# Attention rounds in four slots: paired products over four row strips, maxima two rounds ahead, and the product with V placed ahead of the long use of the work bank

## The chip, the cores and the metric

The kernel runs on one core of one Trainium2 chip. The metric is the device time of one execution in microseconds (us). A core has five engines that run beside each other: TensorE (PE in the profile; its weight loads are PEld), VectorE (DVE), ScalarE (ACT), GpSimd (POOL) and SyncE (SP, which here only starts transfers). Each engine works through its own instructions in order and waits on semaphores for the others.

## The reference

Four layers on x of shape (32, 256, 128), all in float32: attention a, a mixture of experts, attention b, the mixture again (with the same weights).

```python
x = x + attn_a(layernorm(x))      # 16 heads of 8, causal
x = x + moe(layernorm(x))         # 8 experts, the best 2 of each token
x = x + attn_b(layernorm(x))      # 16 heads of 8, causal, window of 128
x = x + moe(layernorm(x))

# attention, for each batch of 256 tokens
scores = q @ k.T * 8 ** -0.5 + mask        # in attn_a, q is mixed by W_cross, shift_weights and gate
y = softmax(scores) @ v @ Wo.T             # attn_a also has biases bq, bk, bv, bo
# moe
out = sum over the 2 chosen experts of p * (gelu(x @ wg + bg) * (x @ w1 + b1)) @ w2 + b2
```

## The kernel before, in words

x stays on chip as 64 tiles of 128 tokens, two tiles to a batch. The four layers are four stages, one after the other. In an attention stage one **round** treats one of the 32 batches, and each engine has a function `step(b, ...)` that writes its work for round b by hand. The rounds are pipelined: while round b forms its probabilities, the row maxima of batch b+1 are found, q, k and v of batch b+1 and b+2 are made, and batches b-1 to b-4 are normalised, projected, added to x and routed to experts.

The 16 heads stand as four groups u = 0 to 3 (row strips of 32 partitions) by four heads j. A `stack_round` copies q and k, each split into a high and a low float32r part, into `q_stack` and `k_stack`, so that a product over 24 rows of one strip is a product at nearly full float32 precision. Each group u is scored twice:

- `max_round(n, u)` writes masked scores with the query in the partition into `ps_scores1` (three PSUM banks), and `row_max` on VectorE reduces them to negated row maxima (`negmax`): one reduction over bank 0 (the 128x128 blocks on one side, here "near") and one over banks 1 and 2 ("wide").
- `score_round(b, u)` writes the transposed scores into `ps_scores0`. The maxima, brought to two extra rows of the strip by `negmax_round`, `copy_negmaxT` and four small transfers on the SP queue, enter as part of the product. ScalarE takes the exponential into `probs`, and `pv_round` multiplies by V into `ps_o`.

Each of these rounds first adds the mask with bf16 products against the identity (`mask`) and then makes eight strip products (four wide of 256 columns, four near of 128). The four uses of `stack_round` per batch alternate between the bank `ps_work` (q, copied out by ScalarE) and bank 0 of `ps_scores1` (k, copied out by VectorE). `ps_work` is also the one bank for transposes, q/k, v, heads and the output projection, so these follow each other by a chain of waits (`free`). Between the attention work lies the routing of the next stage: VectorE's chains `variance`, `route_norm`, `route_z`, `compare`, `choose`, `place`, `stage_rows`, TensorE's `xrT_round`, `logits_round`, `counts_round`, and on ScalarE a square root, for which the tables are swapped twice in each round. GpSimd scatters the rows of a batch with four indirect transfers. The loop holds two rounds; the first and the last rounds are written out.

## Time and profile before

| what | value |
|---|---|
| median of 3 runs (lowest to highest) | 2578.18 us (2575.02 to 2584.71) |
| the profiled execution: its time / its span | 2576.92 us / 2573.9 us |
| mean granted TensorE clock | 0.938 of full speed |
| busy: PE, PEld, DVE, ACT, POOL | 86%, 63%, 69%, 51%, 28% |

The span runs from the first to the last instruction; the 3.0 us around it are launch and end. All rows are from this one execution. Shares over the whole span are means over four stages: the two attention stages take the stretches from about 27 to 870 us and from about 1302 to 2140 us, and the two mixtures lie behind them. A clock of 1.00 is TensorE's 2.4 GHz, 0.50 is 1.2 GHz.

### The profile page before, as it was taken

Reading aid. Unit: us, or ns where it says so; the run is one execution under the profiler, and the core shown is the slowest. Engines: PE = TensorE matmul, PEld = TensorE weight load, DVE = VectorE, ACT = ScalarE, POOL = GpSimd, SP = SyncE. Lnnn points to the kernel's source line nnn. Section 1 sums busy time; section 2 is a strip of 40 time slices with the busy share of each in tenths; the row PEclk is TensorE's granted clock in tenths of the full one; section 3 lists DMA queues with packets and bytes.
Section 4 is the critical chain, followed back from the end, with each engine's and each line's share of the span. In section 5 each row is a group of like instructions: output and inputs, shape, how many; then the busy total and the mean of one; then the engine's idle time right before and its main releaser. Section 6 shows DMA issues by size and latency. Waiting matters only on the chain.

```text
span 2573.9 us, 58100 instructions
## 1 busy us (share of the span) xinstructions
PE 2215.4 (86%) x19238; PEld 1632.5 (63%) x19238; DVE 1766.6 (69%) x5065; ACT 1318.2 (51%) x2156; POOL 722.0 (28%) x735
## 2 busy tenths in 40 slices
PE   3999999999899499999559999999999984999991
PEld 2555555555555399999535555555555544999991
DVE  4467677777776577777655677777677766777773
ACT  1455555555554356666314555555555553666660
POOL 0001111111111346666510111111111113666664
PEclk9999999999998599999759999999999996999995
DMA  3000000000000167776610000000000004677667
GB/s 92 2 7 14 10 14 12 11 13 10 14 14 11 55 226 233 230 227 229 185 43 3 11 10 13 10 14 13 10 13 10 15 15 132 233 232 231 226 227 204
DMA packets 127770, 210.63 MB, mean 82 GB/s; under 512 B 16599, under 2 KB 98136, under 8 KB 127320
## 3 DMA queue, kind: packets, MB, share of 16 engines
q1 hardware_dynamic: 110040, 172.74, 21.0%
q0 software_dynamic: 17408, 35.95, 4.1%
q10 hardware_dynamic: 256, 1.07, 0.2%
q8 instruction: 41, 0.67, 0.1%
q14 instruction: 25, 0.20, 0.0%
HBM read 167.49 MB, written 42.24 MB: 81 GB/s over the span
## 4 chain that ended last, share of the span: by engine, by line
PE 38%; DVE 22%; issue 21%; POOL 13%; DMA 2%; DVEq 1%; SPq 1%; ACT 1%; POOLq 0%; ACTq 0%
POOL y_by_token L561 9%; DVE negmax L939 7%; PE ps_scores L1300 5%; PE ps_scores L1333 4%; PE ps_scores L1305 4%; POOL probs L556 3%; DVE negmax L937 3%; PE ps_scores L1350 3%; PE ps_scores L1335 2%; PE ps_work L1290 2%; PE ps_scores L1309 2%; PE ps_work L1242 2%; PE ps_o L1371 1%; PE ps_scores L1262 1%; PE ps_scores L1352 1%
## 5 line engine op out<-in xcount | busy, mean ns | idle before, releaser
L532 POOL DMA_INDIRECT x_by_slot<-rows,slot_now x256 | 247.2, 966 | 1491.3 <-DVE rows L1087 1429.1
L637 ACT ACTIVATE probs<-ps_scores 128x1536 f32<-128x1536 f32 x256 | 372.0, 1453 | 84.9 <-PE ps_scores L1352 84.3
L561 POOL DMA_INDIRECT y_by_token<-probs,y_row x288 | 338.8, 1176 | 164.6 <-POOL probs L556 117.2
L601 ACT ACTIVATE gelu<-ps_scores,w 128x256 f32<-128x256 f32 x576 | 242.0, 471 | 245.5 <-PE ps_scores L1176 244.4
L836 DVE SCALAR_TENSOR_TENSOR probs<-ps_scores,w,gelu 128x256 f32<-128x256 f32 x576 | 252.3, 479 | 154.1 <-ACT gelu L601 154.0
L937 DVE TENSOR_REDUCE negmax<-ps_scores 128x4 f32<-128x512 f32 x256 | 177.1, 692 | 258.3 <-PE ps_scores L1335 258.2
L1174 PE MATMUL ps_scores<-moe_hi 128*128 128x256 f32 x1152 | 350.5, 304 | 4.0 <-DVE moe_lo L859 4.0
L1176 PE MATMUL ps_scores<-moe_hi,moe_lo 128*128 128x256 f32 x1152 | 326.5, 283 | 0.0
L1175 PE MATMUL ps_scores<-moe_lo,moe_hi 128*128 128x256 f32 x1152 | 326.2, 283 | 0.0
L939 DVE TENSOR_REDUCE negmax<-ps_scores 128x4 f32<-128x1024 f32 x256 | 310.9, 1215 | 0.0
L1185 PE MATMUL ps_scores<-w,probs 128*128 128x128 f32 x2304 | 304.5, 275 | 2.0 <-DVE probs L836 2.0
L1185 PEld LDWEIGHTS ps_scores<-w,probs 128*128 128x128 f32 x2304 | 282.8, 192 | 2.5 <-DVE probs L836 2.4
L1174 PEld LDWEIGHTS ps_scores<-moe_hi 128*128 128x128 f32 x1152 | 221.0, 192 | 4.8 <-DVE moe_lo L859 4.8
L1175 PEld LDWEIGHTS ps_scores<-moe_lo,moe_hi 128*128 128x128 f32 x1152 | 221.2, 192 | 0.0
L1176 PEld LDWEIGHTS ps_scores<-moe_hi,moe_lo 128*128 128x128 f32 x1152 | 220.5, 191 | 0.0
L1333 PEld LDWEIGHTS ps_scores<-k_stack,q_stack 24*128 24x128 f32 x1024 | 143.3, 193 | 87.1 <-issue 87.1
L1333 PE MATMUL ps_scores<-k_stack,q_stack 24*128 24x256 f32 x1024 | 197.0, 313 | 0.0
L854 DVE TENSOR_TENSOR moe_lo<-w,moe_hi 128x1024 fp32r<-128x1024 f32 x144 | 176.6, 1226 | 27.9 <-ACT moe_hi L590 19.7
L1350 PEld LDWEIGHTS ps_scores<-q_stack,k_stack 26*128 26x128 f32 x1024 | 140.8, 190 | 84.2 <-issue 84.2
L1350 PE MATMUL ps_scores<-q_stack,k_stack 26*128 26x256 f32 x1024 | 194.0, 309 | 0.0
L1335 PE MATMUL ps_scores<-k_stack,q_stack 24*128 24x128 f32 x1024 | 176.7, 293 | 0.0
L1352 PE MATMUL ps_scores<-q_stack,k_stack 26*128 26x128 f32 x1024 | 174.1, 290 | 0.0
(205 smaller groups left out, 4582.6 us busy)
## 6 DMA issues: line engine op xcount, KB each, us to landing
w<-in_experts SPq DMA_DIRECT2D x144, 836.0 KB, 4.3
x_slots<-x_by_slot SPq DMA_DIRECT2D x144, 130.0 KB, 4.3
w<-y_by_token SPq DMA_DIRECT2D x64, 256.0 KB, 3.8
y_by_token<-probs,y_row POOLq DMA_INDIRECT x288, 3.2
q_stack<-negmaxT SPq DMA_DIRECT2D x256, 8.0 KB
x_by_slot<-rows,slot_now POOLq DMA_INDIRECT x256, 2.3
out<-x SPq DMA_DIRECT2D x4, 1024.0 KB, 9.7
x_by_slot<-in_no_rows ACTq DMA_DIRECT2D x8, 130.0 KB, 3.4
```

The costliest lines, as they stand in the source:

```text
L532: pool.indirect_dma_start(out=x_by_slot, in_=rows[:, par, j, c, :], in_offset=None, out_offset=bass.IndirectOffsetOnAxis(ap=slot_now[:, pa ...
L561: pool.indirect_dma_start(out=y_by_token, in_=y[:, par, s_, :], in_offset=None, out_offset=bass.IndirectOffsetOnAxis(ap=y_row[:, par, s_:s ...
L637: nc.scalar.activation(probs[:, u % 2, :], scores, ACT.Exp).then_inc(a.exp, 1)
L836: last = nc.vector.scalar_tensor_tensor(hid[:, par % 2, c, :], ps_up(c), w[:, par, B_UP + c:B_UP + c + 1], gelu[:, c, :], ALU.add, ALU.mult)
L937: nc.vector.tensor_reduce(negmax[:, 0, u ^ 1, :], ps[:, 0, :].rearrange("p (j k) -> p j k", j=G), AX.X, ALU.max, negate=True)
L939: nc.vector.tensor_reduce(negmax[:, 1, u, :], ps[:, 1:3, :].rearrange("p a (j k) -> p (a j) k", j=2), AX.X, ALU.max, negate=True).then_inc ...
L1174: mm(out_c, w_hi[:, par % 2, cols], hi, start=True, stop=False)
L1175: mm(out_c, w_hi[:, par % 2, cols], lo, start=False, stop=False)
L1176: last = mm(out_c, w_lo[:, par % 2, cols], hi, start=False, stop=True)
L1185: last = mm(ps_y[par % 2][:, s_, :], hid[:, par % 2, c, s_ * P:(s_ + 1) * P], w[:, par, W_DOWN + c * D:W_DOWN + (c + 1) * D], start=(c == ...
L1333: last = mm(ps[:, 1 + j // 2, (j % 2) * S:(j % 2) * S + S], q_stack[wide, par, j, P:S], k_stack[wide, par, j, :], start=False, stop=True, ...
L1350: last = mm(ps[:, 1 + j // 2, (j % 2) * S:(j % 2) * S + S], k_stack[wide, par, j, 0:P], q_stack[wide, par, j, :], start=False, stop=True, ...
```

## The change

A round is now four slots of one shape, and the loop holds four rounds (`SPAN = 4`).

- `pair_round(b, u)` replaces `max_round` and `score_round`. It masks both tiles and then issues their products interleaved, one after the other on four different strips. The maxima are two slots further ahead: slots 0 and 1 find those of groups 2 and 3 of batch b+1, slots 2 and 3 those of groups 0 and 1 of batch b+2. `row_max` signals after its near and after its wide reduction.
- `stack_round` is called twice per batch instead of four times. The selection is over strips of 32 rows, and consecutive products go to two strips and two banks (`ps_work` and bank 0 of `ps_scores1`). ScalarE copies all four results (`copy_stacks`); VectorE's copies of k are gone. The rounding to float32r parts moves from ScalarE to VectorE, which now reads an SBUF copy of q and k (`split_qk`).
- `pv_round` is one piece, and both halves of the heads collect in the two columns of `ps_o`: one `copy_pv`, one `heads_round` and one `normalise` per batch instead of two. In each slot `pv_round` stands ahead of `stack_round` or `qk_round`.
- The addition to x moves from VectorE to GpSimd, behind a copy by ScalarE (`copy_y`); the routing's square root and reciprocal become one `pow` on GpSimd, and ScalarE's table swaps are gone. Logits and counts share 64 columns of bank 0 and are copied out by ScalarE (`copy_lc`).
- The bias bo of attention a enters as three bf16 parts through one 128-row product. Some setup is added (reordered Wk, bk and Wq, the parts of bo).
- The prologue is two steps deeper and the tail one step.

```diff
-                def max_round(n, u, par):
...
-                def score_round(b, u, par):
...
+                def pair_round(b, u, k):
+                    n, r, kn = (b + 1, u ^ 2, (k + 1) % SPAN) if u < 2 else (b + 2, u ^ 2, (k + 2) % SPAN)
+                    maxima, scores = ps_scores[1], ps_scores[0]
...
+                    for j in range(G):
+                        wide, near = (1 + j // 2, slice((j % 2) * S, (j % 2) * S + S)), slice(j * P, (j + 1) * P)
+                        if live(n):
+                            at = strip(r, SPLIT)
+                            to_max = mm(maxima[:, wide[0], wide[1]], q_stack[at, kn, j, P:S], k_stack[at, kn, j, :],
+                                        start=False, stop=True, skip_group_check=True)
+                        if live(b):
+                            at = strip(u, SPLIT + NEG_MAX_ROWS)
+                            to_exp = mm(scores[:, wide[0], wide[1]], k_stack[at, k, j, 0:P], q_stack[at, k, j, :],
+                                        start=False, stop=True, skip_group_check=True)
...
+                def bank_0_free(b, slot):
...
+                    if slot == 2 and live(b + 2):
+                        pe.wait_ge(a.max, 8 * b + 17)
...
+                def stack_round(n, i, free):
+                    wait(free)
+                    pe.wait_ge(a.qk_split, 2 * n + 2)
+                    bank_0_free(n - 2, i)
+                    for what in range(2):
+                        for kind, part in enumerate((qk_hi, qk_lo)):
+                            for odd, ps in enumerate((ps_work, ps_k)):
+                                g = 2 * i + odd
+                                strip = slice(g * ROWS, (g + 1) * ROWS)
+                                last = mm(ps[:, what, :], sel[strip, 2 * what + kind, g, :], part[strip, what, :],
+                                          start=(kind == 0), stop=(kind == 1))
...
+                def step(b, k, free):
+                    free = (a.o, 2 * b - 2) if live(b - 2) else free
+                    pair_round(b, 0, k)
+                    if live(b - 2):
+                        free = oT_round(b - 2, (k - 2) % 2, free)
+                    if live(b - 1):
+                        pv_round(b - 1, 3, (k - 1) % 2)
+                    if live(b + 2):
+                        free = stack_round(b + 2, 0, free)
+                    pair_round(b, 1, k)
+                    if live(b - 2):
+                        free = y_round(b - 2, free)
                     if live(b):
+                        pv_round(b, 0, k % 2)
+                    if live(b + 2):
+                        free = stack_round(b + 2, 1, free)
+                    pair_round(b, 2, k)
+                    if live(b + 4):
+                        free = xnT_round(b + 4, k, free)
+                    if live(b + 1) or e and (live(b - 3) or live(b - 4)):
+                        bank_0_free(b, 2)
+                    if e and live(b - 3):
+                        logits_round(b - 3)
+                    if e and live(b - 4):
+                        counts_round(b - 4)
+                    if live(b + 1):
+                        negmax_round(b + 1)
+                    if live(b):
+                        pv_round(b, 1, k % 2)
+                    if live(b + 3):
+                        free = qk_round(b + 3, (k + 3) % SPAN, free)
+                    pair_round(b, 3, k)
+                    if live(b + 1):
+                        free = v_round(b + 1, (k + 1) % SPAN, free)
+                    if e and live(b - 2):
+                        bank_0_free(b, 3)
+                        xrT_round(b - 2)
+                    if live(b):
+                        pv_round(b, 2, k % 2)
                     if live(b - 1):
+                        free = heads_round(b - 1, free)
+                    return free
...
+                def split_qk(n):
+                    dve.wait_ge(a.qk, n + 1)
+                    if later(n):
+                        dve.wait_ge(a.stack_ps, 2 * n)
+                    nc.vector.tensor_copy(qk_hi[:], qk[:]).then_inc(a.qk_split, 1)
+                    dve.wait_ge(a.qk_split, 2 * n + 1)
+                    nc.vector.tensor_tensor(qk_lo[:], qk[:], qk_hi[:].bitcast(F32), ALU.subtract
+                                            ).then_inc(a.qk_split, 1)
...
+                def add_to_x(b):
+                    pool.wait_ge(a.y, b + 1)
+                    pool.sem_inc(s_turns, 1)
+                    pair = bass.ds(2 * b, QT)
+                    pool.tensor_tensor(x[:, pair, :], x[:, pair, :], y_att[:], ALU.add).then_inc(a.x, 1)
+                def root(r):
+                    pool.wait_ge(e.var, VAR_STEPS * r + VAR_STEPS - 1)
+                    pool.tensor_tensor(root_now[:], var[:], minus_half[:], ALU.pow).then_inc(e.var, 1)
```

**TensorE, the scores.** Before, in the loop of attention a, one group of scores and then one group of maxima (the operands `window_kq` and `causal` are the masks of scores and of maxima; `q_stack,k_stack` are scores, `k_stack,q_stack` maxima):

```order
L1371 MATMUL ps_o<-probs,v 32x128 x4
L1300 MATMUL ps_scores<-window_kq,ident_bf 128x512
L1309 MATMUL ps_scores<-window_kq,ident_bf 128x2x128 x2
L1350 MATMUL ps_scores<-q_stack,k_stack 128x256
L1352 MATMUL ps_scores<-q_stack,k_stack 128x128
...
L1300 MATMUL ps_scores<-causal,ident_bf 128x512
L1309 MATMUL ps_scores<-causal,ident_bf 128x2x128 x2
L1333 MATMUL ps_scores<-k_stack,q_stack 128x256
L1335 MATMUL ps_scores<-k_stack,q_stack 128x128
```

Now, slot 0 of the same loop (L1431 and L1439 are maxima, L1435 and L1443 scores; the four rows come four times):

```order
L1399 MATMUL ps_scores<-causal,ident_bf 128x2x128 x2
L1399 MATMUL ps_scores<-window_kq,ident_bf 128x2x128 x2
L1386 MATMUL ps_scores<-window_kq,ident_bf 128x512
L1386 MATMUL ps_scores<-causal,ident_bf 128x512
L1431 MATMUL ps_scores<-qk_stack 128x256
L1435 MATMUL ps_scores<-qk_stack 128x256
L1439 MATMUL ps_scores<-qk_stack 128x128
L1443 MATMUL ps_scores<-qk_stack 128x128
...
L1367 MATMUL ps_work<-ident,o 128x128 x2
L1464 MATMUL ps_o<-probs,v 32x256 x4
L1467 MATMUL ps_o<-probs,v 32x128 x4
L1347 MATMUL ps_work<-qk_hi,sel 128x256
```

Two mask-and-product blocks with other work between them have become one block, and both halves of the product with V stand between it and the stack.

**VectorE, from the probabilities' sums to the slots.** Before, in the loop, from the normalising of one half to the copy of k:

```order
L969 RECIPROCAL rden<-ps_scores 128x16
L972 TENSOR_TENSOR o<-ps_scores,rden 128x2x64
...
L980 TENSOR_TENSOR x<-x,ps_work 128x256
L1004 BN_STATS stats<-x 128x6
...
L1062 TENSOR_REDUCE chosen_p<-chosen_p 128x4
...
L952 TENSOR_SCALAR k_stack<-ps_scores,ones_rows 128x512
L1071 TENSOR_TENSOR pos<-ps_scores,next_slot 128x16
```

Now, the whole of slot 3:

```order
L1011 TENSOR_REDUCE negmax<-ps_scores 128x4
L1013 TENSOR_REDUCE negmax<-ps_scores 128x4
...
L1039 RECIPROCAL rden<-ps_work 128x32
...
L1041 TENSOR_TENSOR o<-ps_work,rden 128x256
L1021 CAST qk_hi<-qk 128x512
L1023 TENSOR_TENSOR qk_lo<-qk,qk_hi 128x512
L1132 TENSOR_TENSOR pos<-lc,next_slot 128x16
...
L1138 TENSOR_REDUCE slot_f<-chosen_pos 128x4
```

The addition to x and the copy of k have left VectorE; the cast `qk_hi` is new there, and one `normalise` over 32 sums stands where there were two over 16.

**VectorE, slot 1 now**, from the last maxima of batch b+1 to the first of batch b+2 (`choose` and `variance` stood behind the normalising before):

```order
L1011 TENSOR_REDUCE negmax<-ps_scores 128x4
L1013 TENSOR_REDUCE negmax<-ps_scores 128x4
...
L1028 CAST negmax_hi<-negmax 128x32
...
L1113 TENSOR_TENSOR tie<-tie,earlier 128x128
...
L1123 TENSOR_REDUCE chosen_p<-chosen_p 128x4
...
L1065 BN_STATS stats<-x 128x6
...
L1073 TENSOR_SCALAR var<-mean_var 128x2
L1007 ISA
```

The two longest routing chains now stand behind each other in one slot, ahead of the maxima of the next batch.

## Rows read from the trace of the kernel before

**Rows 1.** Windows: us, busy us (count) of PE, PEld, DVE, ACT, POOL, clock, DMA.

```profile
141.40:796.50 655.10, 596.05 (x5553) 382.43 (x5551) 471.76 (x1448) 365.21 (x535) 100.01 (x104) 0.98 0.04 12
1374.30:2085.00 710.70, 654.85 (x5873) 387.44 (x5871) 504.76 (x1538) 393.37 (x574) 99.84 (x104) 1.00 0.04 11
804.00:828.00 24.00, 22.98 (x141) 13.42 (x145) 11.79 (x30) 9.09 (x11) 3.84 (x4) 0.53 0.04 12
```

**Rows 2.** Line L667, once per round, in each attention stage: first and last start.

```profile
L667 ACT CAST negmaxT<-ps_scores x32: 362/362/364, 61.0 to 830.5; 32x256 fp32r<-32x256 f32 x32
L667 ACT CAST negmaxT<-ps_scores x32: 362/362/367, 1335.8 to 2101.6; 32x256 fp32r<-32x256 f32 x32
```

**Rows 3.** Timeline of PE, stage a: start us, duration, engine, line, names.

```profile
401.17 0.66 PE L1275 MATMUL ps_work<-ident,pv 128*128 128x128 f32 x4
401.76 0.64 PE L1368 MATMUL ps_o<-probs,v 128*32 128x256 f32 x8
...
402.55 0.39 PE L1300 MATMUL ps_scores<-window_kq,ident_bf 128*128 128x512 bf16 x1
...
403.09 0.38 PE L1350 MATMUL ps_scores<-q_stack,k_stack 26*128 26x256 f32 x1
...
403.31 0.28 PE L1350 MATMUL ps_scores<-q_stack,k_stack 26*128 26x256 f32 x1
403.37 0.27 PE L1352 MATMUL ps_scores<-q_stack,k_stack 26*128 26x128 f32 x1
403.43 0.27 PE L1350 MATMUL ps_scores<-q_stack,k_stack 26*128 26x256 f32 x1
...
403.77 0.39 PE L1380 MATMUL ps_scores<-ident,negmax 128*32 128x128 f32 x2
404.00 0.60 PE L1275 MATMUL ps_scores<-ident,pv 128*128 128x128 f32 x4
...
407.64 0.39 PE L1262 MATMUL ps_work<-qk_hi,sel 128*128 128x256 f32 x1
...
408.31 0.43 PE L1371 MATMUL ps_o<-probs,v 128*32 128x128 f32 x8
...
410.88 0.51 PE L1401 MATMUL ps_scores<-router,xrT 128*128 128x8 f32 x4
...
419.79 0.70 PE L1235 MATMUL ps_work<-xnT,wq_t 128*128 128x256 f32 x2
...
420.85 0.64 PE L1368 MATMUL ps_o<-probs,v 128*32 128x256 f32 x8
```

**Rows 4.** Timeline of PE, stage b: one group of scores.

```profile
1506.11 0.39 PE L1300 MATMUL ps_scores<-window_kq,ident_bf 128*128 128x512 bf16 x1
...
1506.86 0.38 PE L1350 MATMUL ps_scores<-q_stack,k_stack 26*128 26x256 f32 x1
```

**Rows 5.** Timeline of DVE in the same round of stage a.

```profile
401.36 0.69 DVE L937 TENSOR_REDUCE negmax<-ps_scores 128x4 f32<-128x512 f32 x1 [0.64 <-PE ps_scores L1335]
...
403.22 0.18 DVE L957 CAST negmax_hi<-negmax 128x32 fp32r<-128x32 f32 x1
...
403.63 0.25 DVE L969 RECIPROCAL rden<-ps_work 128x16 f32<-128x16 f32 x1
...
407.73 0.49 DVE L1004 BATCH_NORM_STATS2 stats<-x 128x6 f32 x2
...
410.46 0.19 DVE L1062 TENSOR_REDUCE chosen_p<-chosen_p 128x4 f32<-128x32 f32 x1
```

**Rows 6.** Groups by line: count, busy us, mean ns, idle time before.

```profile
L854 DVE TENSOR_TENSOR moe_lo<-w,moe_hi 128x1024 fp32r<-128x1024 f32 x144 | 176.6, 1226 | 27.9 <-ACT moe_hi L590 19.7
...
L952 DVE TENSOR_SCALAR k_stack<-ps_scores,ones_rows 128x512 fp32r<-128x512 f32 x128 | 96.2, 751 | 93.5 <-PE ps_scores L1263 86.5
...
L556 POOL TENSOR_TENSOR probs<-probs,y_prob 128x256 f32<-128x256 f32 x144 | 87.7, 609 | 150.7 <-DVE probs L847 150.5
```

**Rows 7.** Line L889, DVE beside additions on POOL: ns min/median/max.

```profile
L889 DVE TENSOR_TENSOR x<-x,w x32: 678/693/1747, 1268.8 to 2560.7; 128x512 f32 x32
```

644 lines of the change are left out of this document (305 added, 339 removed).

## The prediction, made before the changed kernel ran

> **What bounds the kernel now.** I read the windows of the two attention stages first, because the change touches nothing else in the loops. TensorE is busy 596.05 of 655.10 us in stage a and 654.85 of 710.70 in stage b, 91% and 92%; VectorE is at 72% and 71%, ScalarE at 56% and 55%, GpSimd at 15% [rows 1]. Then the line that runs once per round: from its first to its last start it takes 769.5 us in stage a and 765.8 in stage b, with 31 rounds between, so a round costs 24.8 and 24.7 us [rows 2]. Of that TensorE works 22.6 us and VectorE 0.72 x 24.8 = 17.9. TensorE is the bound, and a change that only moved waits could win at most 2 us per round. What matters is how much TensorE time goes away, and whether VectorE and the hand-overs then hold the round.
>
> **TensorE: what goes away.** One group of scores takes from 402.55 to 403.77, 1.22 us: mask 0.54, products 0.68 [rows 3]. A wide product starts 0.12 us after the wide one before it (403.31, 403.43), and the near one on another strip starts between them at 403.37 and costs nothing extra. The first step takes 0.22 instead of 0.12, so the switch from the full-height mask to the strips costs 0.10. So two strips work side by side. For four strips no row exists. Lower bound: the four run together, and 16 products take the 0.68 that eight take. Upper bound: each takes its 0.06 start spacing, 16 x 0.06 + 0.2 = 1.16. The nearest row, a near product hidden behind the wide one of another strip, speaks for the lower, and I take 0.68. A pair is then 0.54 + 0.54 - 0.10 + 0.68 = 1.66 us in stage a. In stage b a mask takes 0.75 (1506.11 to 1506.86) [rows 4], and a pair 0.75 + 0.75 - 0.10 + 0.66 = 2.06. Against 2 x 1.22 each pair saves 0.78, four of them 3.1 us per round.
>
> A stack use takes 0.67 (407.64 to 408.31) for four products 0.12 apart [rows 3]. Four uses become two of eight products, and if two strips run together a use stays at 0.67: 1.3 saved. One of the two heads rounds (0.59, from 401.17 to 401.76) goes. TensorE falls from 22.6 to about 22.6 - 3.1 - 1.3 - 0.6 = 17.6 us. The bias product of stage a gets shorter too; I leave it out, since the round is set elsewhere, as the next part shows.
>
> **The round after, slot by slot.** I follow the start of the near reduction of `row_max` from slot to slot, always by the later of what TensorE and VectorE need. A `row_max` takes 1.86 (401.36 to 403.22) and its near half 0.69 [rows 5]. For hand-overs I choose 0.1 after VectorE and 0.2 after TensorE (products end when the next row starts at 401.17, the reduction starts at 401.36) [rows 3, 5].
>
> - Slot 0 to 1 is a ring through the maxima tile: 1.86 + 0.1 + pair 1.66 + 0.2 = 3.8 (b: 4.2). VectorE's other work here (`compare`, `norm`) is behind it, and so are 0.79 for V (401.76 to 402.55) and 0.67 for the stack.
> - Slot 1 to 2 is VectorE's: `row_max` 1.86, `split_negmax` 0.41 (403.22 to 403.63), `variance` and `choose` 2.92 (407.73 to 410.46 plus 0.19) [rows 5], 0.1 of gap: 5.3. TensorE waits here.
> - Slot 2 to 3: `bank_0_free` holds TensorE until the near reduction is done, 0.69 + 0.1. Behind that wait stand logits and counts 0.6 (the logits row is 0.51), `negmax_round` 0.23 (403.77 to 404.00), V 0.79, q and k 1.06 (419.79 to 420.85) [rows 3], then the pair 1.66 and 0.2: 5.3 (b: 5.7). This is the new wait of the change: TensorE's whole slot queues behind one reduction that itself started late.
> - Slot 3 to 0: near 0.69 + 0.1, `xrT_round` 0.23 (two transposes, as in `negmax_round`), V 0.79, heads 0.59, 0.2, and only then VectorE can normalise. Two operations on the double shape: the reciprocal row is 0.25 for half [rows 5], the product lies between that and 0.75 of L952, together 0.8. `split_qk`: the low part is L854 on half its columns, about 0.65; the cast has no row, its bounds are 0.18 (a small cast, L957) [rows 5] and 0.75 (L952, 512 columns) [rows 6], I take 0.5; with the wait between them 1.2. `place` is four small dependent operations, each like L1062's 0.19, 0.8. Sum 5.4.
>
> A round is 3.8 + 5.3 + 5.3 + 5.4 = 19.8 us in stage a and 20.6 in stage b. TensorE's 17.6 fits in it, at 85 to 89% busy. Over 31 rounds: 769.5 - 31 x 19.8 = 155.7 and 765.8 - 31 x 20.6 = 127.2, together 283 us.
>
> **What costs nothing, and under which cover.** ScalarE loses its table swaps and one copy of heads and gains copies of k, y and logits; at 56% of 24.8 it works 13.9 us, under 19.8. The addition on GpSimd costs about the 0.61 of L556 [rows 6] and is needed only by `variance`, late in slot 1. The `pow` has no row; below nothing it cannot be, and above I take L556's 0.61; it lies under the `row_max` of slot 2, 1.86, and would show only beyond that. The four transfers of the maxima follow `copy_negmaxT` in slot 2 and are needed a slot later, over 5 us. The deeper prologue and tail and the added setup have no rows of their own; some ten small operations like L957's 0.18 per setup and one sparse round of tail per stage, I charge 8 us for all, with bounds 0 and 25.
>
> At one place the trace warns. The same addition on VectorE takes 0.69 us as a median and 1.75 at most while GpSimd adds beside it [rows 7]. The Trainium skill's page "SBUF — State Buffer", section "Who interferes with whom", says that a VectorE instruction with two SBUF inputs contends with a GpSimd instruction that reads SBUF, that a copy in a two-port mode contends too, and that the later one blocks; by that rule the new addition meets only PSUM reductions and costs nothing if it lands under `row_max`. From the rows: if the addition lands on `choose` instead, VectorE loses up to 0.61 in slot 1, 62 x 0.61 = 38 us. I take 0.
>
> **Sum.** 2576.92 (profiled, 1.3 under the median of the runs) - 283 + 8 = 2302 us.
>
> **Rivals.**
> 1. *Four strips do not run together.* Pairs cost 0.48 more. Slots 0 and 2 pass it on, slots 1 and 3 hide it behind VectorE: 62 x 0.96 = 60 us, 2362. For it: no row shows more than two strips. Against it: the hidden near product.
> 2. *Waits take more back.* Every slot is now a ring over two or three engines with little slack, where before TensorE ran ahead. If each slot loses 0.6 us more (the contention above, ScalarE's stack copies coming late for `bank_0_read`, the heads coming late for `normalise`), a round is 22.2 and the time 2302 + 62 x 2.4 = 2451. For it: four places where one late item holds a whole queue. Against it: I have already charged the later of two engines in each slot.
> 3. *The clock, slower than before.* From 804 to 828 us TensorE was granted 0.53 though it was busy 22.98 of 24.00 us, while the stage's mean was 0.98 [rows 1]. If the new waits bring the lower level about often, TensorE's 17.6 us become 35.2 and set the round, 15.4 over 19.8. The gain of 275 us is gone after 275 / 15.4 = 18 of 62 rounds; with 25 such rounds the time is 2687. For it: TensorE now waits in slots 1 and 2 in every round. Against it: stage b had waits too, at 92% busy, and stayed at 1.00 [rows 1].
> 4. *The change moves only waits and frees no TensorE time* (strips serial in pairs and stacks alike, VectorE's slots longer than summed): within 0.5% of before. Against it: the heads and mask switches alone go.
>
> **How the numbers follow.** The forecast, 2302 with its own range 2235 to 2340 (the cast and hand-overs shorter or longer, 25 to 60 us), has 0.47. Rival 1, alone or with part of 2, up to 2400, has 0.23. Rival 2 beyond 2400 has 0.18, half of it under 2455. Rival 3 above 2590 has 0.07, rival 4 0.02, and below 2235 lies 0.03. So 2235 to 2455 holds 0.79. Faster by over 0.5% (what a measurement of this kernel can tell from no change, 13 us): 0.47 + 0.23 + 0.18 + 0.03 = 0.91; the same 0.02; slower 0.07.
>
> **What would show it.** In the changed profile: the spacing of L667's successor near 19.8 and 20.6 us, with slot 0 the shortest; 16 strip products in 0.7 us (1.2 for rival 1); TensorE waiting on `negmax` ahead of the logits; VectorE waiting on the heads ahead of the reciprocal; the cast near 0.5 and the addition on GpSimd near 0.6; a clock near 1.00 in both stages. The mixtures should stand where they were, at about the same length. Wrong would make it: a clock near 0.5 over many rounds, a wait on ScalarE's stack copies ahead of the near mask, or VectorE's busy time over 17 us per round.

## The result, and the profile after

The changed kernel takes 2442.19 us, the median of 4 runs (2440.5 to 2444.83), against 2578.18: a ratio of 0.947, 95% interval 0.945 to 0.9491. It is faster by 136 us, where 276 were forecast. The profiled execution took 2441.85 us, its span is 2438.7 us.

First the windows of the two attention stages, the same two views as [rows 1 and 2]. The columns are the stretch, its length, busy us (count) of PE, PEld, DVE, ACT and POOL, the clock and the DMA share.

```profile
172.10:749.20 577.10, 484.11 (x5026) 299.35 (x5029) 395.69 (x1242) 285.53 (x475) 130.48 (x146) 0.84 0.05 14
1388.30:1941.90 553.60, 468.40 (x5000) 272.61 (x4996) 396.93 (x1241) 283.99 (x475) 129.97 (x146) 0.94 0.04 14
```

TensorE fell from 91 and 92% busy to 84 and 85%, and its granted clock from 0.98 and 1.00 to 0.84 and 0.94. The work that L667 did is now at L707, still once per round:

```profile
L707 ACT CAST negmaxT<-ps_scores x64: 346/350/362, 71.2 to 1958.8; 32x256 fp32r<-32x256 f32 x64
```

Split by stage with the starts of the same line in the timeline (765.9 is the last of stage a, 1283.1 the first of stage b), the span divides like this:

| us | before | after | difference | forecast |
|---|---|---|---|---|
| to the first L667 / L707 | 61.0 | 71.2 | +10.2 | |
| 31 rounds of stage a | 769.5 | 694.7 | -74.8 | -155.7 |
| between the stages | 505.3 | 517.2 | +11.9 | |
| 31 rounds of stage b | 765.8 | 675.7 | -90.1 | -127.2 |
| to the end of the span | 472.3 | 479.9 | +7.6 | |
| the three outer pieces | | | +29.7 | +8 |

So the miss of 140 us is 81 in stage a, 37 in stage b and 22 in the deeper prologue and tail; each mixture takes 350 us from its first to its last product (L1174 before, L1230 now), as before. Here is one round of stage b at the full clock, the starts of the near reduction (L1011) and of the work around it on VectorE (start us, duration, engine, line, operation; in brackets the idle time before it and what ended it):

```profile
1432.89 0.69 DVE L1011 TENSOR_REDUCE negmax<-ps_scores 128x4 f32<-128x512 f32 x1 [1.88 <-PE ps_scores L1439]
...
1435.49 0.36 DVE L1039 RECIPROCAL rden<-ps_work 128x32 f32<-128x32 f32 x1 [0.77 <-PE ps_work L1358]
1435.88 0.42 DVE L1041 TENSOR_TENSOR o<-ps_work,rden 128x256 f32<-128x256 f32 x1
1436.22 0.42 DVE L1021 CAST qk_hi<-qk 128x512 fp32r<-128x512 f32 x1
1436.67 0.69 DVE L1023 TENSOR_TENSOR qk_lo<-qk,qk_hi 128x512 fp32r<-128x512 f32 x1
...
1438.01 0.69 DVE L1011 TENSOR_REDUCE negmax<-ps_scores 128x4 f32<-128x512 f32 x1
...
1442.07 0.69 DVE L1011 TENSOR_REDUCE negmax<-ps_scores 128x4 f32<-128x512 f32 x1 [0.59 <-PE ps_scores L1439]
...
1447.82 0.69 DVE L1011 TENSOR_REDUCE negmax<-ps_scores 128x4 f32<-128x512 f32 x1 [0.40 <-PE ps_scores L1439]
...
1453.37 0.69 DVE L1011 TENSOR_REDUCE negmax<-ps_scores 128x4 f32<-128x512 f32 x1 [1.87 <-PE ps_scores L1439]
```

Slot 3 to 0 took 5.12 us (forecast 5.4), 0 to 1 4.06 (4.2), 1 to 2 5.75 (5.3), 2 to 3 5.55 (5.7). Their sum is 20.5 us where 20.6 was forecast. The steady round at the full clock is as long as the prediction has it. What the prediction lacks are the rounds that are not like this one.

The pair that ends ahead of 1432.89, on TensorE, first and last products of the four strips:

```profile
1432.10 0.38 PE L1431 MATMUL ps_scores<-qk_stack 24*128 24x256 f32 x1
1432.10 0.38 PE L1435 MATMUL ps_scores<-qk_stack 26*128 26x256 f32 x1
1432.10 0.32 PE L1439 MATMUL ps_scores<-qk_stack 24*128 24x128 f32 x1
1432.11 0.32 PE L1443 MATMUL ps_scores<-qk_stack 26*128 26x128 f32 x1
...
1432.56 0.28 PE L1431 MATMUL ps_scores<-qk_stack 24*128 24x256 f32 x1
1432.77 0.71 PE L1332 MATMUL ps_work<-wv_t,xnT 128*128 128x128 f32 x4
```

Four strips start within 0.01 us, and all 16 products are through in 0.67 us (1432.10 to 1432.77): rival 1 is out.

Now the idle time of TensorE that no slot of the forecast had. The waits of TensorE in the window of stage a (line waited at, releaser: us in total, times, longest), and the row of one of them in stage b with what ScalarE does meanwhile:

```profile
PE ps_scores L1399 <- ACT qk_stack L696: 39.8, 25, 1.7
PE ps_work L1347 <- DVE negmax L1011: 17.1, 21, 1.1
PE ps_scores L1487 <- DVE negmax L1011: 11.6, 25, 0.9
PE ps_scores L1399 <- issue: 10.3, 4, 2.8
```

```profile
1442.70 0.37 ACT L727 COPY y_att<-ps_work 128x256 f32<-128x256 f32 x1 [1.23 <-PE ps_work L1379]
1442.97 1.46 ACT L672 ACTIVATE probs<-ps_scores 128x1536 f32<-128x1536 f32 x1
1444.31 0.69 ACT L694 ACTIVATE qk_stack<-ps_scores,ones_rows 128x512 fp32r<-128x512 f32 x1
1444.88 0.70 ACT L696 ACTIVATE qk_stack<-ps_work,ones_rows 128x512 fp32r<-128x512 f32 x1
```

```profile
1443.85 0.27 PE L1347 MATMUL ps_scores<-qk_lo,sel 32*128 32x256 f32 x1
1445.64 0.60 PE L1395 MATMUL ps_scores<-window,ident_bf 128*128 128x512 bf16 x2 [1.52 <-ACT qk_stack L696]
```

In slot 2 `pair_round` waits for the second stack copy ahead of its first mask, though only the strip products read the stack. The products of that stack end at about 1444.12; the two copies of ScalarE stand behind the copy of y and the exponentials and end at 1445.58. TensorE idles 1.52 us with 1.4 us of masks behind the wait that do not read the stack. In stage a the same piece is 1.67 us, and this is what stands behind it:

```profile
256.30 0.39 PE L1399 MATMUL ps_scores<-causal,ident_bf 128*128 128x256 bf16 x2 [1.67 <-ACT qk_stack L696]
256.53 0.44 PE L1399 MATMUL ps_scores<-window_kq,ident_bf 128*128 128x256 bf16 x2
256.76 0.63 PE L1386 MATMUL ps_scores<-window_kq,ident_bf 128*128 128x512 bf16 x1
```

```profile
250.00:255.00 5.00, 4.24 (x59) 2.74 (x55) 4.44 (x14) 3.45 (x6) 0.74 (x1) 1.00 0.00 0
255.00:256.00 1.00, 0.00 (x0) 0.00 (x0) 0.90 (x5) 1.00 (x3) 0.00 (x0) 1.00 0.03 8
256.00:257.00 1.00, 0.70 (x5) 0.56 (x6) 0.65 (x5) 0.17 (x1) 0.00 (x0) 0.86 0.00 0
257.00:258.00 1.00, 1.00 (x6) 0.25 (x8) 0.74 (x4) 0.00 (x0) 0.00 (x0) 0.50 0.00 0
258.00:264.00 6.00, 5.72 (x47) 3.68 (x48) 3.85 (x14) 2.19 (x4) 1.36 (x2) 0.50 0.02 5
264.00:270.00 6.00, 5.84 (x52) 3.52 (x51) 1.82 (x2) 2.71 (x6) 3.26 (x4) 0.75 0.14 47
```

The clock column (the third from the right) falls from 1.00, which is 2.4 GHz, to 0.50, 1.2 GHz, right behind the idle piece, and comes back some 10 us later; the mask rows go from 0.39 to 0.63 us. Such falls, of 3 to 10 us, come in most rounds of stage a. The kernel before had no idle piece of this size there: in the windows of [rows 1] TensorE never stood idle for more than 0.8 us at a time, in either stage. The longest wait of stage a is this one (us in total, times, longest):

```profile
PE ps_scores L1413 <- DVE chosen_bf L1056: 17.1, 22, 0.8
```

I count low-clock time as twice the missing share, added up over stretches of 5 us: before it was 54 us in the 31 rounds of stage a and 22 in those of stage b, after it is 209 and 93.

In stage b about half of it has another source: 44 of the 93 us lie in the four falls that come with the following pauses. Four times, once per jump back of the loop that now holds four rounds, VectorE stands still without waiting for anything that the profile shows, and TensorE stands idle behind it:

```profile
1633.00 0.19 DVE L1138 TENSOR_REDUCE slot_f<-chosen_pos 128x4 f32<-128x32 f32 x1
1636.38 0.69 DVE L1011 TENSOR_REDUCE negmax<-ps_scores 128x4 f32<-128x512 f32 x1 [3.19 <-issue]
...
1637.12 0.58 PE L1347 MATMUL ps_work<-qk_hi,sel 32*128 32x256 f32 x1 [3.43 <-DVE negmax L1011]
```

```profile
1633.00:1636.00 3.00, 0.69 (x16) 0.26 (x8) 0.18 (x1) 1.66 (x2) 0.00 (x0) 0.95 0.01 3
1636.00:1640.00 4.00, 2.88 (x13) 1.55 (x14) 3.16 (x9) 1.61 (x3) 0.00 (x0) 0.50 0.01 2
...
1655.00:1660.00 5.00, 4.84 (x40) 3.06 (x40) 1.32 (x3) 1.47 (x5) 3.48 (x4) 0.88 0.14 47
```

These pauses are 3.03 to 3.23 us in stage b (1547.95, 1636.38, 1732.20, 1824.41). In stage a TensorE has them itself, 2.44 to 2.78 us, ahead of L1399 (the `issue` row above). The round that holds a pause is 27.6 to 28.0 us in stage a and 25.7 to 29.4 in stage b. The attention loops of before have no such pause. The queues that bring instructions carried more packets too (before q8 41 and q14 25):

```profile
q8 instruction: 96, 1.57, 0.3%
q14 instruction: 77, 0.63, 0.1%
```

The Trainium skill's page "Runtime: NRT & Kernel Launch", section "Instruction fetch mechanics", says that fetching ahead is sequential and that a taken branch whose target isn't held makes the engine wait until it is fetched. The pauses agree with that rule, and here they last 2.4 to 3.2 us. The packets alone do not tell a pause: with the loops written out they are 112 and 49, and no pause is left. What the clock adds to the pauses the experiments show in part.

### The profile page after: what moved, and what is told of

The parts are those of the page before. It is cut to its first block, busy times and chain, and to the rows that moved or that the text cites. A ratio compares the mean times of both kernels' runs of the same rounds, so it can differ in the third digit from the quotient of the medians.

```text
span 2438.7 us, 56634 instructions
## 1 busy us (share of the span) xinstructions
PE 1972.5 (81%) x18888; PEld 1461.7 (60%) x18888; DVE 1650.7 (68%) x4757; ACT 1173.9 (48%) x2094; POOL 818.4 (34%) x863
## 4 chain that ended last, share of the span: by engine, by line
PE 36%; issue 24%; POOL 15%; DVE 15%; ACT 6%; DMA 2%; DVEq 1%; POOLq 0%; SPq 0%; ACTq 0%
POOL y_by_token L596 10%; DVE negmax L1011 5%; PE ps_scores L1395 5%; PE ps_scores L1386 4%; PE ps_o L1464 4%; PE ps_scores L1431 4%; POOL probs L591 4%; DVE negmax L1013 3%; ACT probs L672 3%; PE ps_scores L1399 3%; PE ps_scores L1439 3%; PE ps_work L1325 2%; PE ps_scores L1487 2%; PE ps_work L1358 2%; ACT qk_stack L694 2%
## 5 line engine op out<-in xcount | busy, mean ns | idle before, releaser
L1011 DVE TENSOR_REDUCE negmax<-ps_scores 128x4 f32<-128x512 f32 x256 | 177.0, 691 | 351.7 <-PE ps_scores L1439 333.4
L1230 PE MATMUL ps_scores<-moe_hi 128*128 128x256 f32 x1152 | 350.4, 304 | 4.0 <-DVE moe_lo L918 4.0
L561 POOL TENSOR_TENSOR x<-x,y_att 128x256 f32 (+1 forms) x64 | 46.7, 730 | 758.9 <-ACT y_att L727 758.8
L1431 PEld LDWEIGHTS ps_scores<-qk_stack 24*128 24x128 f32 x1024 | 155.8, 210 | 130.3 <-issue 130.3
L1230 PEld LDWEIGHTS ps_scores<-moe_hi 128*128 128x128 f32 x1152 | 220.5, 191 | 4.8 <-DVE moe_lo L918 4.8
L1431 PE MATMUL ps_scores<-qk_stack 24*128 24x256 f32 x1024 | 212.5, 332 | 0.0
L1435 PE MATMUL ps_scores<-qk_stack 26*128 26x256 f32 x1024 | 208.8, 326 | 2.3 <-issue 2.3
L1439 PE MATMUL ps_scores<-qk_stack 24*128 24x128 f32 x1024 | 192.5, 312 | 0.0
L1443 PE MATMUL ps_scores<-qk_stack 26*128 26x128 f32 x1024 | 188.3, 306 | 0.0
```

The costliest lines, as they stand in the source:

```text
L1011: nc.vector.tensor_reduce(negmax[:, 0, u ^ 1, :], ps[:, 0, :].rearrange("p (j k) -> p j k", j=G), AX.X, ALU.max, negate=True).then_inc(a.m ...
L1230: mm(out_c, w_hi[:, par % 2, cols], hi, start=True, stop=False)
L1431: to_max = mm(maxima[:, wide[0], wide[1]], q_stack[at, kn, j, P:S], k_stack[at, kn, j, :], start=False, stop=True, skip_group_check=True)
L1439: to_max = mm(maxima[:, 0, near], q_stack[at, kn, j, 0:P], k_stack[at, kn, j, 0:P], start=False, stop=True, skip_group_check=True)
```

## The experiments

Each was timed beside the kernel before on the same chip, and its ratio is to that. The median of before lay between 2577.6 and 2580.4 us each time, so medians of different experiments are compared directly below. "a" and "b" are the 31 rounds of each stage, "low" the low-clock time in them, all in us of the profiled execution. That one is mostly within 10 us of the median; for vector_loop_of_two it is 15 us and for stack_before_v 23 us below it, so their stage columns flatter them.

| kernel | median us | ratio (95%) | a | b | low a | low b |
|---|---|---|---|---|---|---|
| the change | 2442.19 | 0.947 (0.945 to 0.9491) | 694.7 | 675.7 | 209 | 93 |
| late_stack_wait | 2395.78 | 0.9288 (0.9259 to 0.9317) | 675.0 | 668.4 | 182 | 107 |
| v_ahead_alone | 2419.15 | 0.9394 (0.9356 to 0.9432) | 694.1 | 652.2 | 263 | 78 |
| late_and_v_ahead | 2300.91 | 0.8929 (0.89 to 0.8959) | 616.9 | 620.0 | 106 | 49 |
| late_v_variance_loops | 2248.63 | 0.8719 (0.8692 to 0.8746) | 587.6 | 601.6 | 65 | 51 |
| vector_loop_of_two | 2440.13 | 0.9481 (0.945 to 0.9512) | 705.3 | 658.2 | 252 | 59 |
| loops_unrolled | 2354.63 | 0.9129 (0.9094 to 0.9163) | 657.4 | 629.9 | 183 | 19 |
| late_wait_filled | 2360.77 | 0.9166 (0.9137 to 0.9194) | 642.8 | 642.8 | 102 | 23 |
| late_wait_unrolled | 2339.16 | 0.9069 (0.9042 to 0.9095) | 631.4 | 646.4 | 112 | 88 |
| late_filled_unrolled | 2298.84 | 0.8904 (0.8864 to 0.8945) | 619.5 | 616.0 | 79 | 18 |
| stack_before_v | 2408.93 | 0.934 (0.9308 to 0.9372) | 657.1 | 660.0 | 137 | 49 |
| v_ahead_of_wait | 2222.03 | 0.8613 (0.8595 to 0.8632) | 572.5 | 586.8 | 44 | 12 |
| variance_later | 2179.44 | 0.8449 (0.8432 to 0.8466) | 557.0 | 569.9 | 10 | 9 |
| variance_later_filled | 2223.1 | 0.8627 (0.8606 to 0.8647) | 567.9 | 589.4 | 21 | 7 |
| strips_apart | 2354.88 | 0.9133 (0.911 to 0.9156) | 648.2 | 636.0 | 157 | 31 |
| before_loops_of_four | 2656.26 | 1.0292 (1.0259 to 1.0325) | 798.6 | 818.0 | 89 | 129 |

### late_stack_wait: the wait for the second stack copy behind the masks

```diff
                     if live(n):
                         bank_0_read(b, u)
                         mask_near(maxima, causal[:])
+                        if r == 0:
+                            pe.wait_ge(a.stack, 4 * n + 4)
```

(the same two lines are taken out ahead of the first mask)

> Of the changed kernel, only TensorE's wait for the second stack copy moves: it stood ahead of the first mask of the maxima in slot 2 (1.67 us of idle time in every round), it stands now ahead of the strip products, so that the masks run while ScalarE still copies. Theory A (the waits within a round, this one above all, let the granted clock fall in stage a in every round, and that is where most of the missing 140 us went): the idle piece shrinks to under 1 us, the low-clock time of stage a falls from 209 us to under 100, the time falls by 40 to 90 us, to 2350 to 2400. Theory B (the missing time is the stop at the loops' back edges, and the clock falls after those stops): a round gains at most the 0.4 us by which the masks start earlier, 25 us in all, the low-clock time stays above 180 us in stage a.

It gave 46 us, inside the range of theory A, but low-clock time in stage a fell only from 209 to 182 us, where theory A had under 100. The pauses at the jumps stayed, and most of the idle piece had only moved: TensorE's wait for the copy in stage a fell from 39.8 to 4.6 us, and its wait for the near reduction ahead of the logits rose from 11.6 to 40.8. The waits of late_stack_wait in stage a:

```profile
PE ps_scores L1487 <- DVE negmax L1011: 40.8, 25, 1.9
PE ps_scores L1431 <- ACT qk_stack L696: 4.6, 25, 0.2
```

### vector_loop_of_two: VectorE's loop as short as before

```diff
-                with dve.Fori(2, NB // SPAN - 1) as i:
-                    for k in range(SPAN):
-                        step(SPAN * i + k, k)
+                with dve.Fori(SPAN, NB // 2 - 2) as i:
+                    for k in range(2):
+                        step(2 * i + k, k)
```

> Of the changed kernel, only VectorE's attention loop is shortened from four rounds to two (its buffers alternate by two, so the work is the same). Theory B: the four pauses of 3.0 to 3.2 us of VectorE in stage b, one per turn of the loop, are pauses of its instruction supply at the jump back, and go; with them go the falls of the clock that follow them: rounds of 26 to 29 us become 20.5 to 22, 4 x 5 to 8 us = 20 to 32 us. Stage a, where it is TensorE that pauses 2.4 to 2.8 us at its own jump, stays. Theory A expects the 12 us of the pauses themselves and no more.

VectorE's pauses are gone, and stage b gained 17.5 us, but stage a lost 10.6 with more low clock, and the median moved by 2 us, less than the spread of its runs (2425.42 to 2450.53). The 20 to 32 us that were expected did not come. In stage a the pauses are TensorE's own, and stayed, as expected; that stage a would lose was not, and why it did stays open.

### loops_unrolled: no jump back on TensorE and VectorE

```diff
-                with pe.Fori(2, NB // SPAN - 1) as i:
-                    for k in range(SPAN):
-                        free = step(SPAN * i + k, k, free)
+                for b in range(2 * SPAN, NB - SPAN):
+                    free = step(b, b % SPAN, free)
```

(and the same on VectorE)

> Of the changed kernel, the attention loops of TensorE and VectorE are written out, without a jump back. Theory B: no pause of 2 us or more is left on either engine, the long rounds (27 to 29 us) are gone in both stages, and the time falls by 60 to 100 us; the low-clock time falls from 302 us to under 120 us. Theory A: 8 pauses x 2.5 to 3.2 us, 22 us, and about 20 more for the clock behind them; the falls of the clock once per round in stage a stay, the time is near 2400. A third possibility: straight code is fetched more slowly than it runs, and pauses come at other places; the time stays or rises.

88 us came off, as expected. No pause over 2 us is left, and the steady rounds of stage b are all 20.5 us: there 31 of them take 629.9 us where the forecast had 638.6. Stage a stays at 657.4 against 613.8, with 183 us of low clock and the wait for the stack copy as before, 38.4 us in 25 waits. Low-clock time of both stages fell from 302 to 202 us, where under 120 was expected: the pauses are not its only source.

### before_loops_of_four: the jump's price in the kernel before

```diff
-                with pe.Fori(2, NB // 2 - 2) as i:
-                    step(2 * i, 0)
-                    step(2 * i + 1, 1)
+                with pe.Fori(1, NB // 4 - 1) as i:
+                    for k in range(4):
+                        step(4 * i + k, k % 2)
```

(and the same on VectorE)

> Of the kernel before, only the attention loops of TensorE and VectorE hold four rounds instead of two; every instruction of a round is the same. If a long loop body is what makes the engines pause at the jump back, pauses of 2 to 3 us appear once in four rounds here too, 10 to 12 jumps in all, and the time rises by 25 to 60 us. If the pauses come from something else in the changed kernel, nothing changes (within 5 us).

The kernel before, with nothing else changed, is 77 us slower with loops of four rounds, ratio 1.0292; 25 to 60 us were expected. Its TensorE has ten pauses of 2.75 to 3.28 us, one in four rounds, like this one on its timeline; VectorE shows none of its own:

```profile
482.57 0.60 PE L1300 MATMUL ps_scores<-window_kq,ident_bf 128*128 128x512 bf16 x1 [2.75 <-issue]
```

So the pause belongs to the length of the loop's body and not to the new order in it. Ten pauses of 3 us are 30 of the 77 us; low-clock time rose from 76 to 218 us.

### late_wait_filled: useless masks against the clock

```diff
-                        mask_wide(maxima, causal[:], window, 1)
+                        for again in range((3 if a.window else 6) if u == 2 else 1):
+                            mask_wide(maxima, causal[:], window, 1)
```

(on top of late_stack_wait; the mask is written again with the same values)

> As late_stack_wait, and in slot 2 the wide masks of the maxima are written three times (stage b) or six times (stage a) instead of once, the same values again, so that TensorE works about 0.9 to 1.1 us more per round in a stretch in which it waited. Theory A: it is idleness that lets the clock fall; with the idle piece filled the clock stays near 1.00 in stage a, and though TensorE has more work the time is below late_stack_wait's by 20 to 60 us, or the same if that one's clock is already up. Theory B: no gain over late_stack_wait, or a loss up to 62 x 0.5 = 31 us.

TensorE has more to do and the kernel is 35 us faster than late_stack_wait. Low-clock time fell from 182 to 102 us in stage a and from 107 to 23 in stage b. TensorE's wait ahead of the logits in stage a fell from 40.8 to 26.4 us. The pauses also changed a little: 10 of 28.9 us in all became 9 of 23.8, so some 5 of the 35 us may be theirs. The same step without loops, late_filled_unrolled below, has no pauses in it. Both are net of what the masks cost.

### late_wait_unrolled and late_filled_unrolled: both repairs

> Changed kernel with the attention loops of TensorE and VectorE written out and with TensorE's wait for the second stack copy behind the masks. If the two causes are separate, their gains add: 2442 - 88 - 46 = 2308, between 2295 and 2325; rounds of stage b fall from 20.5 to 20.0 or a little over. If the gain of the later wait was only in the clock that the unrolling also mends, the time stays near 2345.

> late_wait_unrolled with the wide masks of slot 2 written three or six times. If idleness alone brings the clock down in stage a, its low-clock time falls below 60 us, its 31 rounds come to 610 to 625 us, and the time is 2270 to 2300. If the clock is up already without it, the extra products cost up to 20 us over late_wait_unrolled.

The first is loops_unrolled with the late stack wait, the second also has the masks. The first missed its number by 31 us: instead of 46, the late wait gave only 15 us here, near the 2345 of the other case. The wait had moved, as in late_stack_wait. This is TensorE in slot 2 of late_wait_unrolled, ahead of the logits:

```profile
1452.58 0.61 PE L1486 MATMUL ps_scores<-router,xrT 128*128 128x8 f32 x4 [1.32 <-DVE negmax L1011]
```

TensorE now reaches `bank_0_free` earlier than VectorE reaches the near reduction, and idles up to 1.7 us there. It is the wait that the prediction put into slot 2 to 3, and the clock now falls behind it: in stage b low-clock time went from 19 to 88 us, where in late_stack_wait it had only gone from 93 to 107. Why it fell more often here stays open.

late_filled_unrolled is 40 us faster than late_wait_unrolled, 2298.84 against 2339.16, though the two differ only in added TensorE work and neither has a pause at a jump. The wait ahead of the logits in stage a fell from 33.3 to 21.6 us and low-clock time of both stages from 200 to 97 us (79 in stage a, where below 60 was expected). This is the cleanest sign that the clock behind the idle pieces costs time: work that no result needs made the kernel faster.

### stack_before_v: V behind the stack in slots 0 and 1

```diff
-                    if live(b):
-                        pv_round(b, 0, k % 2)
                     if live(b + 2):
                         free = stack_round(b + 2, 1, free)
+                    if live(b):
+                        pv_round(b, 0, k % 2)
```

(in slot 0 likewise, on top of loops_unrolled)

> loops_unrolled with the product with V behind the stack in slots 0 and 1 instead of ahead of it. In slot 1 ScalarE's stack copies are what slot 2 waits for; the stack would come up to 0.8 us earlier, but ScalarE is in the exponential until then, so the copies start at the same time: within 15 us of loops_unrolled. In slot 0 the stack waits for the near reduction, and V now queues behind that wait: if that matters, up to 0.8 us per round, 50 us slower.

54 us slower, a little more than I had as the limit. The profiled execution is 32 us above that of loops_unrolled, and all of it is in stage b: there TensorE's wait at the stack products for the near reduction rose from 10.2 to 29.4 us, with 11.9 us more for the copy of y. In stage a the same wait rose from 20.8 to 40.2, but the wait for the stack copy fell from 38.4 to 24.7 and low-clock time from 183 to 137, and the stage stayed as long. So V ahead of the stack is worth its place by the medians, and the forecast's reason for slot 0 holds for stage b.

### v_ahead_of_wait: V ahead of the wait in slot 2 too

```diff
+                    if live(b):
+                        pv_round(b, 1, k % 2)
                     if live(b + 1) or e and (live(b - 3) or live(b - 4)):
                         bank_0_free(b, 2)
```

(on top of late_wait_unrolled; it stood behind `negmax_round`)

> This is late_wait_unrolled (the second stack copy awaited behind the masks, both loops written out; 2339 us) with the product with V of slot 2 issued ahead of TensorE's wait for VectorE's near reduction, which is 33.3 us over 24 waits in that run. Theory (TensorE stands idle there once a round, and real work of about 0.8 us put ahead of the wait fills it): 0.5 to 0.8 us off each round, and a little more of the clock kept in stage a, so 2290 to 2315 us. Rival (the near reduction is the pace: VectorE's own chain decides, and TensorE only waits at another line): no change, 2335 to 2345 us. Second rival (the scores come later behind the product and the exponentials go late): slower, 2350 to 2370 us.

117 us where 25 to 50 were expected. The wait of the row above is 0.54 us now:

```profile
1454.40 0.61 PE L1486 MATMUL ps_scores<-router,xrT 128*128 128x8 f32 x4 [0.54 <-DVE negmax L1011]
```

Most rounds of stage a took 20.8 to 21.9 us and now take 18.4, and low-clock time from 112 to 44 us in stage a, from 88 to 12 in stage b. I had counted the 0.8 us of work and too little for the low clock that the wait carries with it.

### v_ahead_alone and late_and_v_ahead: do the pieces add up?

> This is the change with one edit: in slot 2 the product with V is issued ahead of TensorE's wait for VectorE's near reduction. The second stack copy is still awaited ahead of the masks, and the loops still hold four rounds. In v_ahead_of_wait the same edit gave 117 us on top of a late stack wait and loops written out. Theory A (TensorE's two idle pieces of a round stand in series, and each costs its own time and the clock behind it): it gives 20 to 60 us here, because the piece of 1.5 us ahead of the masks and its fall of the clock stay, so 2380 to 2420 us. Theory B (the piece ahead of the masks is the only one that matters and the product only shifts it): 2435 to 2450 us, no change.

> This is the change with two edits, the second stack copy awaited behind the masks and the product with V ahead of TensorE's wait in slot 2, both loops still of four rounds. It is v_ahead_of_wait (2222 us) without the written-out loops. Theory (each jump back costs an idle piece of 2.4 to 3.2 us and a stretch at the lower clock behind it; between late_stack_wait and late_wait_unrolled that was 57 us): 2265 to 2300 us. Rival (with fewer other idle pieces the clock stays up behind a jump, so that only the pauses themselves remain, 8 of about 3 us): 2240 to 2255 us.

On the changed kernel with its loops, V ahead alone gives 23 us, the late wait alone 46, both 141. They do not add up: with either idle piece left in the round the clock still falls as often, and only when both are cut short does it mostly stay. Stage a shows it, with 209 us of low clock for none, 182 and 263 for one, 106 for both. V ahead alone came out at the edge of its range, since stage a did not gain at all; the other, at 2300.91, lies 1 us beyond its range of 2265 to 2300. Against v_ahead_of_wait the jumps cost 79 us here. Their eight pauses are 23 us by the trace; low-clock time is 154 us against 56, and the rest of the price goes along with that.

### variance_later, variance_later_filled and late_v_variance_loops

```diff
-                    if e and live(b - 2):
-                        variance(b - 2)
 
                     if live(b + 2):
                         row_max(b + 2, 0)
+                    if e and live(b - 2):
+                        variance(b - 2)
```

(VectorE; `route_norm` moves behind `route_z` of the same slot. The second kernel adds the masks, the third has the loops of four.)

> This is v_ahead_of_wait with VectorE's variance moved from slot 1 to slot 2, behind its row maximum, and the route's normalisation to slot 2's end. Theory (slot 1 to 2, 5.3 to 5.75 us, is VectorE's work plus the wait that it causes): that slot falls towards 4.5 us and the round by 0.5 to 1.0 us where slot 2 doesn't grow by the same, 2250 to 2280 us. Rival (slot 2 to 3 is VectorE's too and takes all that slot 1 gives): the same as v_ahead_of_wait within 10 us.

> This is variance_later with the filling mask products of late_wait_filled (the wide mask of the maxima six times in stage a and three times in stage b, in slot 2). It changes no result. Theory (what is left of stage a's excess over the 19.8 us round is the clock): the low-clock time of stage a falls from about 100 us towards 60, and the time by 20 to 40 us against variance_later. Rival (TensorE has no idle time left there, so that the products only lengthen the slot): 1.3 us for 5 more products of 0.26 a round in stage a, about 40 us slower.

> This is late_and_v_ahead with VectorE's variance in slot 2, or variance_later (2179 us) without the written-out loops. Theory: the jumps back cost what they cost in late_and_v_ahead against v_ahead_of_wait, so 2215 to 2260 us. If the price of a jump is only its pause, 2200 to 2215 us. Rival (with VectorE's slot 1 shorter, its own pause at the jump falls under TensorE's work and disappears): within 10 us of 2179 us.

variance_later is the fastest of all, 2179.44 us, and was expected at 2250 to 2280 because v_ahead_of_wait had been expected too slow; against it the gain is 43 us, within the 0.5 to 1.0 us a round of the theory. Its steady rounds are 17.8 us in stage a and 18.6 in stage b, at this clock:

```profile
170.00:590.00 420.00, 380.17 (x4674) 243.66 (x4672) 366.36 (x1161) 265.63 (x441) 135.61 (x139) 0.99 0.06 18
```

Here the masks only cost, 44 us, as the rival had it: with 19 us of low clock left in both stages there is next to nothing for them to give back. With the loops of four the same kernel takes 69 us more, 2248.63, inside its range.

### strips_apart: the eight products of the maxima first, then the eight of the scores

```diff
-                        if live(b):
-                            at = strip(u, SPLIT + NEG_MAX_ROWS)
-                            to_exp = mm(scores[:, wide[0], wide[1]], ...
...
+                    for j in range(G):
...
+                        if live(b):
+                            at = strip(u, SPLIT + NEG_MAX_ROWS)
+                            to_exp = mm(scores[:, wide[0], wide[1]], ...
```

> This is loops_unrolled (2354.6 us) with each pair's products issued as all eight of the maxima and then all eight of the scores, so that at most two different strips stand next to each other. It tests what the overlap of four strips is worth, the step that rival 1 of the prediction denied. Theory (the overlap is real, and TensorE has it on the path in the slots of a pair): 16 products take 1.16 to 1.3 us in place of 0.67, some 0.5 us twice a round, 20 to 60 us slower. Rival (VectorE and ScalarE set these slots, TensorE has room): the products take longer and the time stays within 10 us.

The time is that of loops_unrolled, 2354.88 against 2354.63 us, but not for the reason of either theory: the edit did not take the strips apart. In its program all eight products of the maxima (L1430, L1433) stand ahead of the first of the scores (L1439, L1442), and this is how the trace has them:

```profile
1441.38 0.38 PE L1430 MATMUL ps_scores<-qk_stack 24*128 24x256 f32 x1
1441.39 0.32 PE L1433 MATMUL ps_scores<-qk_stack 24*128 24x128 f32 x1
1441.41 0.38 PE L1439 MATMUL ps_scores<-qk_stack 26*128 26x256 f32 x1
1441.41 0.32 PE L1442 MATMUL ps_scores<-qk_stack 26*128 26x128 f32 x1
...
1441.85 0.27 PE L1430 MATMUL ps_scores<-qk_stack 24*128 24x256 f32 x1
1441.88 0.28 PE L1439 MATMUL ps_scores<-qk_stack 26*128 26x256 f32 x1
1442.08 0.44 PE L1317 MATMUL ps_work<-ident,xn 128*128 128x128 f32 x2
```

The first product of the scores starts 0.03 us behind the first of the maxima and 0.44 ahead of the last. The 16 take 0.70 us instead of 0.67. What serial strips would cost stays open, as no run made them serial, and no run shows where between the program and the strips the order changes.

## Why the prediction was wrong

**Right.** Three of the four slots, and the work in them. A pair is 2.06 us in stage b (1430.71 to 1432.77), as forecast; 16 strip products take 0.67; slots 0 to 1, 2 to 3 and 3 to 0 came within 0.3 us and the round at the full clock is 20.5 against 20.6. VectorE waits for the heads ahead of the reciprocal (0.77 us), TensorE waits on `negmax` ahead of the logits (0.43 us in that round), and the cast is 0.42 where 0.5 was chosen. The addition on GpSimd is 0.73 us and ran at 1443.26 beside `row_max` and a cast, outside `choose`. The reduction beside it took 1.21 us, as the one of the slot before did without it, so it cost VectorE nothing, and the sum's 0 for it stands. The mixtures stayed at 350 us each.

**The step that failed first** is "Slot 1 to 2 is VectorE's: ... TensorE waits here". TensorE does wait, but first for ScalarE's second stack copy, ahead of the masks, and so the pair starts late: VectorE then idles another 0.40 us for it. The prediction's own test for being wrong, "a wait on ScalarE's stack copies ahead of the near mask", names it, with the place a little off: it stands ahead of the wide mask. I had followed TensorE's work and VectorE's through the slot, but not ScalarE's queue: y, exponentials, then two copies of 0.69 and 0.70 us. In length that is only 0.45 us a round, 5.75 instead of 5.3.

**The step that failed with more money on it** is the clock, "a clock near 1.00 in both stages": it was 0.84 and 0.94. Rival 3 had the mechanism and 0.07 of the chance. Its price of 15.4 us for a round at the lower level was too high, since a round is at that level for a part only: the rounds of stage a with some 10 us of it are 23 to 24 us, those without 19.5 to 20.2. What spoke against it, that stage b had waits before and stayed at 1.00, was no evidence: those waits, read in the windows of [rows 1], were at most 0.8 us long, and the pieces after the change are 1.5 to 1.7. That low clock costs time, and that filling or removing the idle pieces gives it back, is shown by late_wait_filled and late_filled_unrolled (work added, 35 and 40 us won), by the pair of v_ahead_alone and late_and_v_ahead, and by variance_later_filled, where with little low clock the same work costs 44. How many of the 118 us missed in the two stages are the clock's own is not measured: removing the jumps gives back 88 with pauses of 23 in them.

**What was not in it at all** are the pauses at the jump back. "The loop holds four rounds" was in the change, and I gave it no price. Removing the jumps gives 88 us on the changed kernel, 57 with the late stack wait, 62 with the masks besides, 79 and 69 with both waits repaired; adding them to the kernel before costs 77. Each figure holds the pauses and the low clock behind them.

**Mis-sized:** the prologue, tail and setup, 8 us in the sum, measured 29.7, beyond the bound of 25. TensorE's 17.6 us a round were nearer 16.3: in variance_later, which has the same work, it is busy 380.17 of 420.00 us, and its rounds there are 18.0 us on average. `pow` took 0.72 us, over the 0.61 that I had as its upper bound, hidden all the same. The pair of stage b was added up with 0.66 us of products where stage a had 0.68, which changes 0.02 us.

**The rivals:** the time, 2442, lies 9 us from rival 2's 2451, but not by its mechanism of 0.6 us more in each slot: three slots were as forecast and the fourth 0.45 us longer. Nearest to it is ScalarE's stack copies coming late, which rival 2 named and did not price apart. It was one idle piece of 1.5 to 1.7 us, eight jumps, and the clock that fell behind both. With the two waits and the jumps out of the way, the kernel went below the forecast, to 2222 and 2179 us. Open stays why the clock falls behind an idle piece of 1.6 to 1.7 us in most rounds of stage a, and seldom behind one of 1.5 to 1.7 us in stage b: the stages differ in their masks too, and no run varied the piece alone. How the price of a jump divides between the pause and the clock is known only by the low-clock times beside it.

## What to carry to other kernels

When a change takes work off TensorE, price each idle piece that it leaves as the piece and the clock behind it, and fill or move them together: here one at a time gave 23 and 46 us, both 141. In each slot, put what needs nothing new ahead of each wait, and each wait right ahead of what reads its data. Count a loop's body: in both kernels four rounds in one body cost 57 to 88 us over two stages against written-out rounds or a body of two.

## What the runs showed of the hardware

- At a jump back over four rounds the engine stood idle for 2.3 to 3.3 us, TensorE in both kernels and VectorE in the changed one; with the kernel before's body of two rounds, and VectorE's body of two in vector_loop_of_two, no such pause shows.
- Products on different strips did not start in the order of the program: the first of eight that stood behind eight others started 0.03 us behind the first of those, by the starts in the trace.
- More work on TensorE made the kernel faster by 35 us where the clock had been low for 289 us, by 40 where it had been low for 200, and slower by 44 where it had been low for 19.
- A `pow` of two columns on GpSimd takes 0.72 us, as long as an addition of 256 columns (0.73).
